# Graph message layer: dense adjacency rows fetched by SyncE with the row number in a register, and a new order of work on all engines

### What is the reference?

```python
def _layernorm(x, axis=-1, eps=1e-05):
    m = jnp.mean(x, axis=axis, keepdims=True)
    v = jnp.var(x, axis=axis, keepdims=True)
    return (x - m) / jnp.sqrt(v + eps)

# x: (1354, 128) f32; adj: (1354, 1354) f32, sparse: its entries grow rarer with the row
# and column number, the diagonal is always set
D = node_feats.shape[-1]
s = node_feats @ msg_w[:, :D].T
d = node_feats @ msg_w[:, D:].T
messages = jax.nn.gelu(s[:, None, :] + d[None, :, :] + msg_b, approximate=False)
aggregated = jnp.einsum('ijd,ij->id', messages, adj)
combined = jnp.concatenate([node_feats, aggregated], axis=-1)
new_feats = combined @ upd_w.T + upd_b
h = jax.nn.gelu(new_feats, approximate=False) + node_feats
mu = jnp.mean(h, axis=-1, keepdims=True)
var = jnp.var(h, axis=-1, keepdims=True)
layer = (h - mu) / jnp.sqrt(var + LN_EPS) * ln_w + ln_b
out = _layernorm(x + layer, axis=-1)
```

### What was edited?

The transfer of the dense adjacency rows leaves GpSimd's indirect DMA. SyncE waits for the row numbers, loads each into a register and starts a plain transfer that reads row `row` of `adj` for all 128 partitions. Beside that, the sum of the input and the last bias (`input_bias`) goes from GpSimd to VectorE, the diagonal weights are made in two parts, `fold_pad` is cleared and the folds are made at the start, the columns of list 0 are found ahead of the maximum of list 1, and VectorE, ScalarE and TensorE get new orders. The last pack now stands ahead of the last list.

```diff
...
     PIECES = ([("list", v) for v in range(WIDE)] + [("pack", 0)] + [("list", v) for v in range(WIDE, HALF)]
-              + [("pack", 1)] + [("list", v) for v in range(HALF, V)] + [("pack", 2)])
+              + [("pack", 1)] + [("list", v) for v in range(HALF, V - 1)] + [("pack", 2), ("list", V - 1)])
     BEFORE_DENSE = WIDE + 3
...
                          allow_slow_non_contiguous=True).then_inc(diag_in, 16)
+            sp.wait_ge(chunks_ready, 1)
+            chunks = sp.value_load(counts[0:1, 0:1], min_val=1, max_val=MAX_CHUNKS)
+            with sp.Fori(0, chunks) as c:
+                sp.wait_ge(chunk_step, c * PREP_STEPS + PREP_STEPS)
+                sp.sem_inc(passed, 1)
+                pairs = sp.value_load(counts[0:1, 1:2], min_val=1, max_val=PAIRS)
+                with sp.Fori(0, pairs) as q:
+                    sp.wait_ge(ix_two_ready, c * (PAIRS + 1) + q + 1)
+                    sp.sem_inc(passed, 1)
+                    for e in range(2):
+                        row = sp.value_load(ix_two[0:1, e:e + 1], min_val=0, max_val=N - 1)
+                        sp.dma_start(arow[e], adj[bass.ds(row, 1), :].rearrange("a n -> (a n)").partition_broadcast(P)
+                                     ).then_inc(arow_in, 16)
             n_out = 0
...
             pool.wait_ge(adj1_pad, 2)
+            pool.memset(fold_pad[:, :, :], 0.0).then_inc(fold_padded, 1)
             pool.memset(base_row[:, :, :], 0.0).then_inc(base_cleared, 1)
...
             ins.then_inc(base_in, 1)
-            pool.memset(fold_pad[:, :, :], 0.0).then_inc(fold_padded, 1)
             pool.memset(diag_v[:, FULL:TILES], 0.0).then_inc(diag_pad, 1)
...
             pool.tensor_copy(pay[:, REST:WIDE, IDCOL], ids[:, 2:4]).then_inc(nodes_in, 1)
-            pool.wait_ge(lnb_in, 16)
-            for k in range(BANKS):
-                a, b = k * TPB, min((k + 1) * TPB, TILES)
-                pool.wait_ge(x_in[k], 16)
-                if b > FULL:
-                    pool.wait_ge(x_pad, 1)
-                    pool.wait_ge(xtail_in, 16)
-                pool.tensor_tensor(xb[:, a:b, :], xt[:, a:b, :], lnb_bc[:, :].unsqueeze(1).broadcast_to([P, b - a, D]),
-                                   ALU.add).then_inc(xb_done, 1)
             pool.wait_ge(table_out, 16 * BANKS)
...
                                         bass.IndirectOffsetOnAxis(row_ix[:, 0:1], 0)).then_inc(x_row_in, 16)
-                pool.wait_ge(chunk_step, c * PREP_STEPS + PREP_STEPS)
-                pool.sem_inc(passed, 1)
-                pairs = pool.value_load(counts[0:1, 1:2], min_val=1, max_val=PAIRS)
-                with pool.Fori(0, pairs) as q:
-                    pool.wait_ge(ix_two_ready, c * (PAIRS + 1) + q + 1)
-                    pool.sem_inc(passed, 1)
-                    for e in range(2):
-                        pool.indirect_dma_start(arow[e], None, adj,
-                                                bass.IndirectOffsetOnAxis(ix_two[:, e:e + 1], 0)).then_inc(arow_in, 16)
             gather(BEFORE_DENSE, len(PIECES))
...
 
-            def self_weights():
-                act.wait_ge(self_lit, 1)
-                for t in range(TILES):
+            def self_weights(n, a, b):
+                act.wait_ge(self_lit, n)
+                for t in range(a, b):
                     ins = nc.scalar.activation(diag_w[:, t, :], ident[:, :], ACT.Copy, scale=self_v[:, t:t + 1])
...
             s_copy(0)
-            signs(0, 2)
+            signs(0, 1)
             s_copy(1)
-            signs(2, 3)
+            signs(1, 2)
             dT_copy()
             s_copy(2)
+            signs(2, 3)
+            s_copy(3)
             signs(3, 4)
-            s_copy(3)
-            signs(4, 5)
             s_copy(4)
             slots(0, 1)
-            signs(5, REST)
+            signs(4, REST)
             slots(1, 2)
...
             weights(0, 2)
+            signs(REST + 1, WIDE)
             slots(2, 3)
-            signs(REST + 1, WIDE)
-            weights(2, 5)
+            weights(2, 4)
             pack_rows(0)
             signs(WIDE, WIDE + 1)
+            weights(4, 6)
+            signs(WIDE + 1, HALF)
             slots(3, 4)
-            signs(WIDE + 1, HALF)
-            weights(5, REST)
+            weights(6, REST)
+            act.wait_ge(diag_in, 32)
+            self_weights(1, 4, TILES)
+            signs(HALF, HALF + 1)
+            weights(WIDE, WIDE + 1)
+            signs(HALF + 1, HALF + 3)
+            pack_rows(1)
             slots(4, 5)
-            signs(HALF, HALF + 2)
-            pack_rows(1)
-            signs(HALF + 2, HALF + 4)
-            signs(HALF + 4, V)
+            signs(HALF + 3, V)
+            weights(REST, WIDE)
+            weights(WIDE + 1, WIDE + 3)
             slots(5, 6)
-            weights(REST, WIDE)
-            act.wait_ge(fold_ready, len(SIZES))
-            weights(WIDE, WIDE + 3)
+            weights(WIDE + 3, WIDE + 4)
+            self_weights(2, 0, 4)
             slots(6, 7)
+            pack_rows(2)
             self_rows()
-            weights(WIDE + 3, WIDE + 4)
-            slots(7, 8)
-            pack_rows(2)
-            act.wait_ge(diag_in, 32)
-            self_weights()
-            slots(8, 11)
+            slots(7, 10)
             heavy_rows()
-            slots(11, 12)
-            weights(WIDE + 4, WIDE + 6)
+            slots(10, 12)
+            weights(WIDE + 4, WIDE + 5)
             slots(12, 13)
...
             update(2)
-            slots(13, 14)
             act.preload_act_table(ACT.Sqrt)
             root(0, 0)
-            weights(WIDE + 6, len(PIECES))
+            weights(WIDE + 5, len(PIECES))
             root(0, 1)
             act.preload_act_table(ACT.Gelu)
-            slots(14, len(PIECES))
+            slots(13, len(PIECES))
             sums(3)
...
 
+            def input_bias():
+                v.wait_ge(lnb_in, 16)
+                for k in range(BANKS):
+                    a, b = k * TPB, min((k + 1) * TPB, TILES)
+                    v.wait_ge(x_in[k], 16)
+                    if b > FULL:
+                        v.wait_ge(xtail_in, 16)
+                    v.tensor_tensor(xb[:, a:b, :], xt[:, a:b, :], lnb_bc[:, :].unsqueeze(1).broadcast_to([P, b - a, D]),
+                                    ALU.add).then_inc(xb_done, 1)
+
+            def self_lights(n, a, b):
+                v.wait_ge(diag_in, 32)
+                link(v.tensor_scalar(light_row[:, a:b], heavy[:, a:b], 0.5, None, ALU.is_le))
+                v.tensor_tensor(self_v[:, a:b], diag_v[:, a:b], light_row[:, a:b], ALU.mult).then_inc(self_lit, 1)
+
             def self_sums():
...
             v.wait_ge(masks, 3)
+            folds()
             largest(0)
-            scan(0)
+            columns(0)
+            largest(1)
             scan(1)
...
             v.wait_ge(adj1_pad, 2)
+            scan(8)
             adds(2, 3)
-            scan(8)
             scan(9)
             adds(3, 4)
+            v.wait_ge(heavy_ready, 1)
+            self_lights(1, 4, TILES)
+            pack_columns(0)
+            pack_nodes(0)
             scan(10)
             flag_mids(1)
-            folds()
             scan(11)
             flag_ranks(1)
-            pack_columns(0)
             scan(12)
             flag_rows(1)
-            adds(4, 5)
             scan(13)
...
             v.tensor_scalar(heavy[:, 2:4], light[:, REST:WIDE], 0.5, None, ALU.is_le).then_inc(heavy_ready, 1)
+            adds(4, 5)
             scan(14)
...
             flag_mids(2)
-            pack_nodes(0)
+            adds(5, 6)
             flag_ranks(2)
             pack_columns(1)
-            self_sums()
+            pack_nodes(1)
             flag_rows(2)
-            pack_nodes(1)
+            adds(6, 7)
             flag_back(2)
...
             prepare_rows(0)
-            adds(5, 6)
+            self_lights(2, 0, 4)
             prepare_ids(0)
             v.sem_inc(row_used, 2)
-            v.wait_ge(diag_in, 32)
-            v.wait_ge(heavy_ready, 2)
-            link(v.tensor_scalar(light_row[:, :], heavy[:, :], 0.5, None, ALU.is_le))
-            v.tensor_tensor(self_v[:, :], diag_v[:, :], light_row[:, :], ALU.mult).then_inc(self_lit, 1)
+            adds(7, 8)
             prepare_pairs(0)
             picks(2)
-            adds(6, 8)
+            self_sums()
+            adds(8, 9)
             pack_columns(2)
             pack_nodes(2)
-            adds(8, 11)
+            adds(9, 12)
             heavy_rows()
-            adds(11, 13)
+            adds(12, 13)
+            input_bias()
             v.wait_ge(xb_done, BANKS)
...
             centre(1)
-            adds(13, 14)
             centre(2)
             scaled(0)
-            adds(14, 15)
+            adds(13, 14)
             norms(0)
-            adds(15, 16)
+            adds(14, 17)
             normed(0)
-            adds(16, len(PIECES))
+            adds(17, len(PIECES))
             centre(3)
...
                 pe.wait_ge(self_gelu, 1)
```

(18 more changed lines are left out.)

### What did one profiled run look like?

The page is one execution under the profiler, slowest core; times in us unless marked ns, Lnnn a source line. Parts: engine busy times, 40 slices in busy tenths (PEclk is TensorE's granted clock), DMA queues, the critical chain, the costliest instruction groups (busy, mean ns, idle before and its releaser), DMA issues.

```text
span 153.4 us, 1786 instructions
## 1 busy us (share of the span) xinstructions
PE 94.3 (61%) x451; PEld 75.5 (49%) x451; DVE 105.9 (69%) x307; ACT 75.6 (49%) x176; POOL 87.9 (57%) x113
## 2 busy tenths in 40 slices
PE   0799907999920944169138777499898621009930
PEld 0686407994610933158137377585463621009910
DVE  6829999969999999998882803403710499997033
ACT  0454867309505899034009995807051639165050
POOL 8999047777777777777772477777877400000000
PEclk9999995555555598555555557789996975555555
DMA  4889999833335332112220194122121100005000
GB/s 103 199 346 343 425 398 220 196 98 104 81 103 105 83 67 56 51 51 51 53 56 21 18 261 167 42 57 59 35 51 51 53 2 0 0 0 149 9 0 27
DMA packets 11182, 16.08 MB, mean 105 GB/s; under 512 B 3252, under 2 KB 8538, under 8 KB 11172
## 3 DMA queue, kind: packets, MB, share of 16 engines
q1 hardware_dynamic: 7892, 9.41, 19.8%
q0 software_dynamic: 2624, 6.13, 15.2%
q10 hardware_dynamic: 656, 0.43, 1.2%
HBM read 14.55 MB, written 1.41 MB: 104 GB/s over the span
## 4 chain that ended last, share of the span: by engine, by line
DVE 29%; PE 19%; issue 14%; DMA 12%; ACT 12%; POOL 11%; ACTq 1%; SPq 1%; DVEq 0%; POOLq 0%
POOL g L451 11%; PE aggp L1243 10%; DVE top_j L735 7%; DMA g<-d_table,top_j 6%; DVE adj_sb L727 4%; ACT adj_sb L535 3%; DVE stats L912 3%; DMA xt<-in_x_dram 3%; DMA adj_sb<-in_adj_dram 3%; PE aggp L1259 3%; DVE pay L729 3%; DVE y L940 2%; PE work_ps L1159 2%; ACT diag_w L551 2%; DVE g L841 2%
## 5 line engine op out<-in xcount | busy, mean ns | idle before, releaser
L451 POOL DMA_INDIRECT g<-d_table,top_j x62 | 61.3, 989 | 24.5 <-issue 16.8
L542 ACT ACTIVATE g<-g 128x512 f32<-128x512 f32 (+1 forms) x20 | 11.2, 581 | 22.5 <-DVE g L841 22.4
L1243 PE MATMUL aggp<-adj_sb,g 128*128 128x128 f32 (+2 forms) x84 | 18.6, 387 | 2.6 <-ACT g L542 2.6
L1243 PE MATMUL aggp<-w_split,g 128*128 128x64 f32 (+4 forms) x52 | 10.1, 349 | 14.7 <-ACT g L542 14.7
L1243 PEld LDWEIGHTS aggp<-w_split,g 128*128 128x128 f32 x52 | 9.9, 287 | 15.2 <-ACT g L542 14.9
L1243 PEld LDWEIGHTS aggp<-adj_sb,g 128*128 128x128 f32 x84 | 14.8, 255 | 5.0 <-ACT g L542 3.0
L729 DVE MAX8 pay<-adj_sb 128x8 f32<-128x1356 f32 x9 | 14.2, 1574 | 0.3
L498 ACT ACTIVATE scratch<-adj_sb 128x1356 bf16<-128x1356 f32 x9 | 11.9, 1327 | 4.8 <-DVE adj_sb L727 4.8
L735 DVE FIND_INDEX8 top_j<-pay,adj_sb 128x8 uint32<-128x1356 f32 x9 | 14.1, 1565 | 0.0
L535 ACT ACTIVATE adj_sb<-ident,pay 128x128 f32<-128x128 f32 x36 | 10.9, 387 | 5.9 <-DVE pay L783 5.9
L1159 PE MATMUL work_ps<-pay,pick 128*128 128x145 f32 x34 | 9.0, 450 | 7.3 <-DVE pick L796 7.3
(11 more groups left out here) (183 smaller groups left out, 217.6 us busy)
## 6 DMA issues: line engine op xcount, KB each, us to landing
adj_sb<-in_adj_dram SPq DMA_DIRECT2D x8, 677.0 KB, 6.8
g<-d_table,top_j POOLq DMA_INDIRECT x62, 2.7
out_dram<-y SPq DMA_DIRECT2D x1, 576.0 KB
xt<-in_x_dram SPq DMA_DIRECT2D x2, 256.0 KB, 4.0
d_table<-d_rows SPq DMA_DIRECT2D x2, 256.0 KB, 5.0
adj_sb<-in_adj_dram SPq DMA_DIRECT2D x1, 391.4 KB
adj<-in_adj_dram SPq DMA_DIRECT2D x1, 253.5 KB, 23.6
adj<-in_adj_dram SPq DMA_DIRECT2D x1, 246.5 KB
```

Source lines behind the costliest of these rows:

```text
L451: pool.indirect_dma_start(g[:, FIRST_SLOT[p] + k, :], None, table, bass.IndirectOffsetOnAxis(ix[:, lo + k:lo + k + 1], 0)).then_inc(g_in[u ...
L542: nc.scalar.activation(gs, gs, ACT.Gelu).then_inc(gelu_done, 1)
L1243: ins = pe.matmul(aggp[:, a:b], g[:, FIRST_SLOT[p] + k, :], w_of(p, k)[:, a - lo:b - lo], start=False, stop=(k == COUNT[p] - 1), skip_grou ...
```

### What were the times without the change?

| what | us |
|---|---|
| three executions | 155.51, 157.6, 156.73 |
| median | 156.73 |
| the profiled execution, its own time | 155.34 |
| its span in the profile | 153.4 |

### What was predicted before the run?

The fixed order of work between about 80 and 118 us, not any one engine, was taken to bound the kernel. Sum: 156.73 - 7.68 - 2.70 + 1.0 + 1.45 = 148.8 us, range 144.5 to 153.6.

### Faster or slower?

Faster: a run takes 4.6% less time than it did.

| | before | after |
|---|---|---|
| median of the runs, us | 157.16 | 149.98 |
| lowest to highest, us | 155.51 to 158.11 | 148.27 to 151.47 |
| profiled execution, its own time / span, us | 155.34 / 153.4 | 148.27 / 146.2 |

The ratio is 0.954, with a 95% interval of 0.940 to 0.968. A second set of runs of the same two kernels gave 0.973, with 0.964 to 0.983, which leaves open whether the gain is above 2%. Each ratio lies outside the other's interval, so the gain is best read as 3 to 5%, or 4 to 7 us.

A forecast was written before the change was run, and what follows sets the result against it.

The forecast's parts named there:

- the fetch by SyncE: GpSimd's queue: moving the dense fetch off it frees a 3.29 us wait and two transfers near 1 us each; worth little itself.
- The term of 7.68 us: ScalarE's wait before piece 5: additions 5 and 6 moved ahead on VectorE were to remove it, a gain of 7.68 us.
- The term of 2.70 us: TensorE's wait for the diagonal weights: making most of them early on ScalarE was to remove it, a gain of 2.70 us.
- The 1.0 us taken back: TensorE becomes the limit and runs dense row terms, with two round trips to ScalarE, ahead of ready pieces: 1.0 us added.
- The 1.45 us added at the end: Piece 13 goes behind the first norm's square root, so its matmuls join TensorE's last stretch: 1.45 us added.
- The path to a slower kernel: Register loads and 128-fold row reads collide with gathers, landing some 30 us after issue: about 161 us; chance of slower 0.04.
- The sum of input and bias: On VectorE it falls into a stretch where VectorE waits for the update, and costs nothing.

### Why was the prediction right, and which of its terms were not?

The prediction was 148.8 us, with 144.5 to 153.6 us; measured were 149.98 us, and 151.31 us in a second set of runs. It said that the fixed order of work between 80 and 118 us bounds the kernel, that the gain comes from waits removed there, and that the fetch by SyncE is worth little by itself. The runs bear that out; the sizes of its terms they bear out less, and that the sum came near is partly luck.

**The main cause.** VectorE used to add `s` to pieces 5 and 6 only behind the counting of the heavy rows, though their data had landed, and ScalarE stood 7.68 us for it. With those additions moved ahead in the kernel before, and nothing else changed, VectorE made them at 73.22 and 76.74 us without waiting for a transfer, and the kernel took 151.42 us against 155.36 us (ratio 0.968), where the whole change gave 0.954 and 0.973 in two comparisons. With the whole change the update, the serial last part, could start at 111.18 us instead of 119.14 us. The kernel after with those additions late again was not run.

**The term of 7.68 us was too large.** The prediction took the whole wait of ScalarE ahead of piece 5 as gain. With the additions moved alone, ScalarE's three waits in that stretch were 1.25, 1.68 and 3.21 us, together 6.14 us, against 7.68 and 1.76 us before: 3.3 us less. The diagonal piece on TensorE started 3.75 us sooner (94.08 against 97.83 us). The kernel was 4.9 us faster by its ratio (3.2% of 155.36); in the one execution with a trace, which took 152.96 us, the update started 2.3 us sooner (116.85 against 119.14 us). What took over was TensorE: it was busy without a gap from 79.75 to 91.3 us, with the products of pack 2 near the end of that work, and ScalarE waited 3.21 us for them.

**The term of 2.70 us was the wrong kind of term.** The prediction took TensorE's wait of 2.70 us for the diagonal weights as a second gain, and that wait did vanish. But the weights were late work in ScalarE's queue, and what they are worth hangs on what stands behind them. In the changed order the dense row terms stand ahead of the diagonal piece and wait for ScalarE's copy of `x_rowT`; with the weights made late again that wait was 5.09 us instead of 1.59 us, and the kernel took 155.03 instead of 151.31 us, so 3.7 us, or about 3 us by the ratios (0.991 and 0.973). The parts are not additive: the old order with early additions and late weights kept 3.2% of gain, the new order with late weights 0.9%. Early weights alone in the kernel before were not tried.

**The 1.0 us taken back was too little.** It stood for two things, TensorE becoming the limit and the dense row terms running ahead of other pieces. The wait for the dense row terms alone was 0.37 us before and 2.20 or 1.59 us in two traces after, so 1.2 to 1.8 us more. TensorE as the limit comes on top: ScalarE's wait of 5.75 us ahead of the copy of pack 2 is a wait for it.

**The 1.45 us added at the end were too many.** Piece 13, moved behind the first norm's square root, was to lengthen the last stretch of matmuls by its 1.45 us. From ScalarE's first copy of the sums to the end it was 34.9 us before (118.50 to 153.4) and 35.65 us after (110.55 to 146.2), so 0.75 us more. The last stretch of matmuls grew by 1.1 us (8.48 to 9.60 us), and the norms in front of it came 0.5 us sooner: 18.8 us from the copy to the first of those matmuls, instead of 19.2 us.

**The fetch and the start gave nothing that can be told from zero.** The fetch by SyncE put into the kernel before alone: 1.001 (0.997 to 1.006). The kernel after with the fetch on GpSimd: 0.973 and 0.954, while the kernel after itself gave 0.954 and 0.973. The path to a slower kernel that the prediction feared, row transfers that land 30 us after issue, did not come: they landed 4.4 and 6.2 us after it, the second at about 90.8 us, and the product that reads the rows started at 93.71 us, held by ScalarE. The Trainium skill, page "DMA: Bandwidth & Descriptors", section "Issuing engine by pattern", calls the descriptor path of SyncE and ScalarE generally faster than GpSimd's; here the landing took 6.2 us from issue for the second row by SyncE in the kernel after and 6.1 us by GpSimd in the kernel before, so the trace does not show it for this transfer, and neither was waited for. The new start alone: 0.992 (0.984 to 1.000), since VectorE then waited 4.07 us for the first gathers (1.34 us before) and 3.05 us for the transfer of list 6. The sum of input and bias, now on VectorE, cost nothing, as the prediction said: it took 1.79 us at 100.64 us, ahead of a wait of 10.69 us.

Up to the start of the update the prediction's terms give 9.4 us; measured were 7.96 us, and 5.8 us in a second trace of the kernel after. Behind it they take 1.45 us back, and 0.75 us was measured. The predicted gain of 7.93 us thus came near the measured 7.2 us with its two largest terms wrong in size and its deductions off both ways, which is luck. The second set of runs, with 4.2 us (2.7% of 156.27), was within the range only.

**The clock moved part of the gain between traces.** The 22 matmuls of the diagonal piece took 4.21 us before, 2.62 us in the kernel after and 4.04 us in a second trace of that same kernel; the granted clock over that stretch was 0.62, 1.00 and 0.63 of full speed. So TensorE was at the upper of its two levels (1.2 and 2.4 GHz) for the whole piece in one execution and for a part of it in the others, though it was busy without a gap in all three. About 1.5 us of the 7.96 us by which the update started sooner are this difference; in the second trace of the kernel after the update started at 113.35 us, 5.8 us sooner than before. The Trainium skill, page "TensorE: Matmul & The Clock Gate", section "What's actually happening", says that the number of matmuls at the slow level at the start of a kernel varies from run to run of one kernel; the two traces show such a difference between executions in the middle of one.

### What carries over to other kernels?

When every engine runs a fixed order, look for a long wait whose input had been ready to compute for some time: the engine in front was busy with something less urgent, and moving one call on it can be worth more than a faster transfer. Do not take the length of such a wait as the gain; follow the engine to its next waits, and take the difference at a place that all the work must pass (with only the additions moved, a wait of 7.68 us gave 3.75 us at the diagonal piece). Reordering one engine makes others sensitive to calls that did not matter before, so parts of such a change must be tried together, and one set of runs of one kernel can lie 2% from the next.

### What did the runs show of the hardware?

VectorE's product of a 128x128 tile at the start lasted 4.65 us in the kernel before, and 0.29 us once GpSimd no longer ran its three additions of the input and the bias (11.71 to 15.14 us). VectorE and GpSimd in the kernel before:

```profile
10.65 4.65 DVE L727 TENSOR_TENSOR adj_sb<-adj_sb,not_ident 128x128 f32<-128x128 f32 x1 [2.87 <-DMA adj_sb<-in_adj_dram]
```

```profile
11.71 3.43 POOL L434 TENSOR_TENSOR xb<-xt,lnb_bc 128x512 f32<-128x512 f32 x3
```

With the new start alone, GpSimd wrote index patterns from 8.65 to 11.99 us, over VectorE's product at 10.24 us, and the product took 0.29 us:

```profile
8.65 3.34 POOL L419 IOTA w_pack<- 1x64 f32 x19
```

In the kernel before VectorE's instruction ended at 15.30 us, just behind GpSimd's last addition. So it looks as if it was held while GpSimd made these additions; both instructions read two tensors from SBUF. The Trainium skill, page "VectorE: DVE Perf Modes", section "Two Vector instructions with no wait between them", says that what an instruction with two SBUF inputs reads second goes through an interface shared with GpSimd. That fits, but no run here separated it from the other things that the start changed. The same three additions take VectorE 1.79 us, at 100.64 us, where it waits anyway.
